# State-space layer of a graph network: convolution taps read from PSUM by halves, gates beside the convolution, channel transposes inside the chunk loop

## The chip, the cores and the metric

The kernel runs on one core of a Trainium2 chip. The metric is device time in microseconds, and a kernel is judged by the median of its runs. The engines are called PE (TensorE: matmuls and transposes), VectorE (DVE), ScalarE (ACT), GpSimd (POOL) and SyncE (SP, transfers). Each works through its own list of instructions in order, and they wait for each other on semaphores.

## What is computed

The whole program is a network of four layers on 2048 tokens of 128 features. Each layer is a graph step and a feed-forward step. The change touches the feed-forward step of the first layer alone, a Mamba-2 block:

```python
zxbcdt = x @ W_in                                   # x is the normed input, 2048 x 128
z, xBC, dt = split(zxbcdt, [256, 640])              # gates, channels (x 256, B 64, C 64), time steps
xp = pad(xBC, 3 rows in front)
conv = conv_b + sum(xp[k:k + L, :] * conv_w[:, k] for k in range(4))
xBC = silu(conv)
xh, B, C = split(xBC)
dt = softplus(dt + dt_bias); A = -exp(A_log)
# 16 chunks of 128 tokens, 4 heads of 64
dA = dt * A;  A_cum = cumsum(dA, inside a chunk);  Lmat = exp(segsum(dA))
xdt = xh * dt
Y_diag = (C @ B.T * Lmat) @ xdt                     # inside a chunk
states = B.T @ (exp(A_cum[-1] - A_cum) * xdt)       # of a chunk, 64 x 256
h = h * exp(A_cum[-1]) + states                     # carried from chunk to chunk
Y_off = (C @ h_before) * exp(A_cum)
Y = (Y_diag + Y_off + xh * D) * silu(z)
out = rmsnorm(Y) * norm_w @ W_out @ W_lin + b_lin   # added to x
```

## The kernel before

Line numbers are those of the kernel before. Everything is on the chip in float32. `XT` holds the normed input transposed, features on partitions. `ps` is the whole of PSUM, eight banks of 512 columns. `arena` is one big tile in which each layer lays out its own tensors with `lay`, at offsets given by hand, so that tensors with disjoint lifetimes share memory. The order on each engine is the order of the code, and all semaphores are written by hand.

**Convolution.** The 384 channels are three thirds of 128, worked in the order `CONV_ORDER` = 2 (B and C), 0, 1 (the 256 channels of x). For each third PE makes four blocks of 512 tokens with channels on partitions (L685). ScalarE reads every block twice (L1242, L1243): a copy into `raw` in SBUF, and an Identity with scale and bias into `conv[m]`, which is the last tap. VectorE adds the other three taps over all 2048 tokens, each from `raw` at another offset (`convolve`, L1596). ScalarE then applies Silu to each third (L1256). Between the triples of taps VectorE does the small operations of softplus; after the third triple it takes the cumulative sums that PE has made (L693, L694) and derives the decays' arguments (L1631 to L1634, `acum_ready`).

**Gates and channel transposes.** For each chunk PE makes the gate product z (L700, one token tile, 256 columns), which ScalarE reads with Silu into `sz` (L1259), and, five chunks later in the same list, the transposes of the three channel thirds into token order (L709, L710), which VectorE copies into `xs` (L1637). All sixteen chunks are done before the loop begins. The rows that feed PE's row transposes (`rowin`, L485, GpSimd) lie where `conv_x[0]` lies, and GpSimd waits for `xs_ps` = 16 before it writes the first.

**Chunk loop.** For chunk c PE does in this order: `rows(c + 1)`, that is four transposes of `rowin` (L722) and the product G = B C (L724); the state product of chunk c (L734); `WARM` = 6 filler matmuls on a constant operand, whose results are overwritten (L739); the four Y products inside the chunk (L742); the Y-from-state product (L747). ScalarE makes the exponentials from the row transposes (L1273), VectorE weighs them with G (`weigh`, L1644, releases `M_ready`), carries the state (L1656, and L1658, the addition of the state product, which releases `h_ready`), and forms Y in four operations (L1663 to L1667, `y_done`). GpSimd makes xdt, xdd and the skip term (L498 to L501, `xdt_ready`) and the row input of chunk c + 2.

There are also three runs of filler matmuls outside the loop (`keep_busy`: 40 at L689, 14 at L704, 16 ahead of the norm). The addition of `blin` to `x` (L1638) stands between the last copy of `xs` and the loop.

## Time and profile before

| | us |
|---|---|
| median of 3 runs | 1515.55 (1515.19 to 1520.32) |
| the profiled execution | 1516.2 |
| its span | 1514.5 |
| PE, VectorE, ScalarE, GpSimd busy in the span | 1292.5, 1236.0, 1003.0, 687.2 |
| state-space layer, from its first convolution matmul to its last Y operation | 85.0 to 215.4 |

How to read the rows further down. A table by stage has, for each stretch of time, its length, then the busy time and the number of instructions of PE, PE's weight loads (PEld), DVE, ACT and POOL, then the granted clock of PE as a share of its full speed, the share of the DMA engines and the GB/s. A timeline row is: start, duration, engine, line, operation, what is written and what is read, how many instructions were merged, and in brackets the idle time of the engine just before and what ended it. A chain row is: start, duration, and the piece of work that everything after it waited for. All times in microseconds from the start of the span, except durations that are said to be in nanoseconds.

### The profile page before, as it was taken

The page shows a single profiled execution, that of the slowest core. Times are in us where ns is not written, and L with a number is a line of the kernel's source. Part 1 is how long each engine was busy: PE and PEld are TensorE (multiplying, and loading weights), DVE is VectorE, ACT ScalarE, POOL GpSimd, SP SyncE. Part 2 cuts the span into 40 slices and gives each one's busy share as a digit, 9 for nine tenths or more (in the row PEclk, how much of TensorE's full clock was granted, in tenths as well). Part 3 has the DMA queues.
Part 4 walks back from the last instruction along what each step waited for, and adds up shares of the span by engine and source line. Part 5 has one row for each costly group of instructions (what it writes and reads, how often), then busy time and mean ns, then how long its engine had stood idle before and what let it go on. Part 6 is the DMA issues. An engine that isn't in the chain of part 4 may idle for free.

```text
span 1514.5 us, 18325 instructions
## 1 busy us (share of the span) xinstructions
PE 1292.5 (85%) x6733; PEld 695.4 (46%) x6733; DVE 1236.0 (82%) x2291; ACT 1003.0 (66%) x1228; POOL 687.2 (45%) x266
## 2 busy tenths in 40 slices
PE   5888997888899979999799877777777789977996
PEld 4445665778577647776445411111211122222443
DVE  6865667898533485678888799999999999999898
ACT  2073336666433334443655599999999999999995
POOL 0002630000000000000600089999999999999996
PEclk9997999999899999999999899999999999999997
DMA  9500000000000000000000252322222232220000
GB/s 379 202 15 0 1 1 29 2 2 1 1 1 1 1 1 0 1 1 1 0 1 1 53 195 84 111 103 93 111 111 85 110 111 97 99 111 1 0 1 28
DMA packets 19792, 81.22 MB, mean 54 GB/s; under 512 B 5371, under 2 KB 9347, under 8 KB 10627
## 3 DMA queue, kind: packets, MB, share of 16 engines
q1 hardware_dynamic: 18838, 73.76, 13.4%
q10 hardware_dynamic: 864, 6.29, 1.0%
q8 instruction: 53, 0.87, 0.2%
q14 instruction: 37, 0.30, 0.1%
HBM read 76.47 MB, written 1.47 MB: 51 GB/s over the span
## 4 chain that ended last, share of the span: by engine, by line
issue 50%; DVE 24%; PE 20%; ACT 4%; DMA 1%; POOL 1%; DVEq 0%; POOLq 0%; ACTq 0%
DVE mask L2118 16%; PE ps L824 4%; PE ps L1128 4%; PE ps L739 2%; PE ps L635 1%; PE ps L1117 1%; DVE arena L1596 1%; PE ps L742 1%; PE ps L1035 1%; DMA arena<-in_adjT 1%; PE ps L747 1%; PE ps L734 1%; DVE mask L1542 1%; PE ps L700 1%; PE ps L1102 1%
## 5 line engine op out<-in xcount | busy, mean ns | idle before, releaser
L2118 DVE SCALAR_TENSOR_TENSOR mask<-ps,w_Wt,mask 128x1024 f32<-128x1024 f32 x426 | 508.1, 1271 | 1.5 <-PE ps L1022 1.5
L1430 ACT ACTIVATE ps<-ps,wstep 128x1024 f32<-128x1024 f32 x486 | 495.6, 1107 | 11.2 <-PE ps L1022 8.1
L1022 PE MATMUL ps<-arena,seld 96*128 96x512 bf16 x972 | 291.1, 385 | 77.2 <-ACT ps L1430 73.2
L545 POOL TENSOR_SCALAR arena<-arena,w_Wt 128x2048 f32<-128x2048 f32 x50 | 271.6, 5433 | 4.9
L508 POOL PARTITION_ALL_REDUCE arena<-arena x2 | 0.7, 372 | 516.0 <-DVE arena L1703 516.0
L824 PE MATMUL ps<-arena,xn 128*128 128x195 bf16 (+1 forms) x768 | 184.8, 275 | 30.2 <-DVE XT L1760 22.5
L1022 PEld LDWEIGHTS ps<-arena,seld 96*128 96x128 bf16 x972 | 64.9, 98 | 275.5 <-ACT ps L1430 249.1
L1022 PE MATMUL ps<-arena,selx 96*128 96x512 bf16 x544 | 163.6, 384 | 30.1 <-DVE mask L2118 27.1
L1326 ACT ACTIVATE xn<-arena 128x1024 bf16<-128x1024 f32 (+1 forms) x128 | 118.6, 933 | 59.0 <-PE ps L824 58.8
L824 PE MATMUL ps<-arena,XT 128*128 128x195 bf16 (+1 forms) x640 | 154.6, 283 | 0.0
L539 POOL TENSOR_TENSOR arena<-arena,mask 128x2048 f32<-128x2048 f32 x25 | 113.2, 4527 | 3.7
L824 PEld LDWEIGHTS ps<-arena,xn 128*128 128x128 bf16 x768 | 75.9, 99 | 62.8 <-DVE XT L1760 31.6
L1022 PEld LDWEIGHTS ps<-arena,selx 96*128 96x128 bf16 x544 | 40.3, 98 | 132.7 <-DVE mask L2118 103.2
L1363 ACT ACTIVATE arena<-ps,w_b1c 128x512 f32<-128x512 f32 x64 | 44.0, 687 | 75.7 <-PE ps L847 72.6
L1930 DVE SCALAR_TENSOR_TENSOR x<-ps,arena,x 128x128 f32<-128x128 f32 x128 | 36.1, 344 | 70.2 <-PE ps L866 70.2
L1756 DVE TENSOR_TENSOR xn<-xn,mask 128x1024 bf16<-128x1024 bf16 (+1 forms) x128 | 71.0, 556 | 23.7 <-ACT xn L1326 22.1
L1391 ACT ACTIVATE arena<-ps,arena 128x512 f32<-128x512 f32 x64 | 44.0, 688 | 62.8 <-PE ps L936 62.7
L945 PEld LDWEIGHTS ps<-arena 128*128 128x128 f32 x512 | 67.0, 191 | 30.7 <-issue 28.2
L2034 DVE TENSOR_TENSOR arena<-arena,mask 128x512 f32<-128x512 f32 x64 | 44.0, 691 | 39.6 <-ACT arena L1391 39.1
L824 PEld LDWEIGHTS ps<-arena,XT 128*128 128x128 bf16 x640 | 62.2, 97 | 15.8
L945 PE MATMUL ps<-arena 128*128 128x129 f32 x512 | 67.8, 275 | 0.7 <-DVE arena L2034 0.7
L866 PEld LDWEIGHTS ps<-arena 128*128 128x128 f32 x512 | 61.7, 192 | 13.4 <-issue 12.9
(412 smaller groups left out, 2358.2 us busy)
## 6 DMA issues: line engine op xcount, KB each, us to landing
mask<-dif_dram SPq DMA_DIRECT2D x25, 1024.0 KB, 4.6
xn<-dif_dram SPq DMA_DIRECT2D x13, 1024.0 KB, 4.5
arena<-dif_dram SPq DMA_DIRECT2D x13, 1024.0 KB, 4.7
arena<-in_adjT SPq DMA_DIRECT2D x10, 1024.0 KB, 8.3
arena<-in_adjT ACTq DMA_DIRECT2D x6, 1024.0 KB, 14.1
arena<-arena SPq DMA_DIRECT2D x12, 128.0 KB, 2.6
x<-in_x SPq DMA_DIRECT2D x1, 1024.0 KB, 7.6
w_w1e<-in_w1e SPq DMA_DIRECT2D x1, 1024.0 KB
```

Source lines behind the costliest of these rows:

```text
L539: i = pool.tensor_tensor(pool_max, pool_max, row, ALU.add)
L545: pool.tensor_scalar(pool_max, pool_max, W["Wt"][:, 3, D - KP + k + 1:D - KP + k + 2], None, ALU.max).then_inc(pool_step_d, 1)
L824: m = mm(ps[:, bank, col:col + 3 * w1], M, a["XP"][h][:, jt, s, :, :].rearrange("p k c -> p (k c)"), start=(jt == 0 and (s == 0 or a["bank ...
L866: m = mm(ps[:, 4 + u % 2, i * D:(i + 1) * D], hT1[:, u % 4, k, i * P:(i + 1) * P], w2e[:, 2 * e + k, :], start=(k == 0), stop=(k == 1), sk ...
L945: m = mm(ps[:, 2 + 2 * (b % 2) + i // 2, i % 2 * (D + 1):(i % 2 + 1) * (D + 1)], Er[:, n % RE, i * P:(i + 1) * P], xn1[:, jt, :], start=(j ...
L1022: m = mm(ps[:, bank + b, :], sel.broadcast_to([3 * GF, P]), xg[:, g, c * BLK:(c + 1) * BLK], start=start, stop=True, skip_group_check=True)
L1128: m = mm(out[:, b * BLK:(b + 1) * BLK], diag(f, k), acc[:, f, cols][:, b * BLK:(b + 1) * BLK], start=start, stop=True, skip_group_check=True)
L1326: A(a["M1"][n % RING], a["row"][h][:, g:g + span], ACT.Relu, bias=a["steep"][:, h, jt:jt + 1], scale=STEEP).then_inc(a["step_act"], 1)
L1363: A(hT1[:, u % 4, k, :], ps[:, n % 4, :], ACT.Gelu, bias=W["b1c"][:, 2 * e + k:2 * e + k + 1]).then_inc(h1_ready, 1)
L1430: A(state, state, ACT.Relu, bias=wstep[:, f, d + 1:d + 2]).then_inc(chain_act, 1)
L1756: V.tensor_tensor(a["M1"][n % RING], a["M1"][n % RING], adjacent(n), ALU.min).then_inc(a["m1_ready"], 1)
L2118: V.scalar_tensor_tensor(dst, src, w, dst, ALU.add, ALU.max).then_inc(max_step, 1)
```

## The change

It has four parts.

1. **Taps.** ScalarE no longer copies the blocks into `raw`. VectorE reads the taps from PSUM itself, in two halves of 1024 tokens per third, in the order `TAPS`; a tap at a half's edge reads into the other half's banks, and the first columns, where the padding was zero, are left out (so a tap has 1021, 1022, 1023 or 1024 columns). Each tap waits for the one of the same half before it. `conv_done` now counts halves. The blocks of the last third are written to the banks of the first and wait for `conv_done` 2. The last two taps of the last third go behind the cumulative sums.
2. **Gates.** PE makes them in 8 groups of two chunks (`gated`, one bank each, three banks in turn), the first as soon as the first half of the second third is tapped. ScalarE applies Silu to a group of 512 columns: five groups before the first half of the last third, three before its second half.
3. **Channel transposes.** Those of chunks 0 and 1 stand before the loop; in the loop those of chunk c + 2 follow `rows(c + 1)` on PE, and VectorE copies them after it has weighed chunk c + 1. `conv_x[0]` moves to the end of `xs`, where each chunk of it is transposed before its place is overwritten.
4. **Order and fillers.** GpSimd makes the first two row inputs once `acum_ready` is set. The state product goes behind the fillers and behind the wait for `M_ready`, and shares a bank with G; `rows` also waits for `h_ready`. `WARM` is 2. The runs of fillers are ten ahead of the first channel transposes and none elsewhere in this layer after the norm. `blin` is added to `x` before the first tap.

On VectorE, at the first third of the convolution (xn is where its result lies), before:

```order
L1610 TENSOR_TENSOR arena<-arena 128x64
L1596 SCALAR_TENSOR_TENSOR xn<-arena,w_convw,xn 128x2048 x3
L1614 TENSOR_SCALAR arena<-arena 128x64
L1616 TENSOR_SCALAR arena<-arena 128x64
L1617 TENSOR_TENSOR arena<-arena 128x64
```

and now:

```order
L1638 TENSOR_TENSOR arena<-arena 128x64
L1640 TENSOR_TENSOR x<-x,w_blin 128x2048
L1621 SCALAR_TENSOR_TENSOR xn<-ps,w_convw,xn 128x1021
L1621 SCALAR_TENSOR_TENSOR xn<-ps,w_convw,xn 128x1022
L1621 SCALAR_TENSOR_TENSOR xn<-ps,w_convw,xn 128x1024
L1621 SCALAR_TENSOR_TENSOR xn<-ps,w_convw,xn 128x1023
L1621 SCALAR_TENSOR_TENSOR xn<-ps,w_convw,xn 128x1024 x2
L1644 TENSOR_SCALAR arena<-arena 128x64
```

Three operations have become six, and the addition of `blin` has come in ahead of them.

On PE, from the convolution matmuls to the first row transposes (w_win,XT of 256 columns are the gates; the 128x128 x2 and 128x64 with ident are the channel transposes), before, where the last three rows of the first piece go on for all chunks:

```order
L685 MATMUL ps<-XT,w_win 128x512 x12
L612 MATMUL ps<-mask 128x512 x40
L693 MATMUL ps<-arena,upper 128x64
L694 MATMUL ps<-arena,ones 128x64
L700 MATMUL ps<-w_win,XT 128x256 x5
L612 MATMUL ps<-mask 128x512 x14
L709 MATMUL ps<-ident,arena 128x128 x2
L710 MATMUL ps<-ident,xn 128x64
L700 MATMUL ps<-w_win,XT 128x256
```

and now:

```order
L682 MATMUL ps<-XT,w_win 128x512 x12
L690 MATMUL ps<-w_win,XT 128x256 x6
L701 MATMUL ps<-arena,upper 128x64
L702 MATMUL ps<-arena,ones 128x64
L690 MATMUL ps<-w_win,XT 128x256 x10
L609 MATMUL ps<-mask 128x512 x10
L714 MATMUL ps<-ident,arena 128x128 x2
L715 MATMUL ps<-ident,xn 128x64
L714 MATMUL ps<-ident,arena 128x128 x2
L715 MATMUL ps<-ident,xn 128x64
L730 MATMUL ps<-ident,arena 128x128 x4
```

All gates now stand ahead of the transposes, and two chunks' transposes lead straight to the row transposes.

On PE in the chunk loop, one chunk before:

```order
L722 MATMUL ps<-ident,arena 128x128 x4
L724 MATMUL ps<-arena,xn 128x128
L734 MATMUL ps<-arena 64x256
L739 MATMUL ps<-mask 128x512 x6
L742 MATMUL ps<-arena 128x64 x4
L747 MATMUL ps<-arena 128x256
```

and now:

```order
L730 MATMUL ps<-ident,arena 128x128 x4
L732 MATMUL ps<-arena,xn 128x128
L714 MATMUL ps<-ident,arena 128x128 x2
L715 MATMUL ps<-ident,xn 128x64
L744 MATMUL ps<-mask 128x512 x2
L747 MATMUL ps<-arena 64x256
L750 MATMUL ps<-arena 128x64 x4
L755 MATMUL ps<-arena 128x256
```

The channel transposes have come in, four fillers have gone, and the state product stands behind the fillers.

The diff, cut to its core:

```diff
-        raw = lay(2, KC - 1 + N, to=XS_END)
-        conv_x = [lay(N, to=ROWIN_AT), lay(N, to=MAMBA_END)]
+        conv_x = [lay(N, to=XS_END - N), lay(N, to=MAMBA_END)]
         conv = conv_x + [conv_bc]
         CONV_ORDER = (2, 0, 1)
-        RZ = 5
-        WARM = 6
+        RZ = 3
+        WARM = 2
+        HALF_N = N // 2
+        TAPS = ((0, 0), (0, 1), (1, 0), (0, 2), (1, 1), (1, 2))
+        Z_BESIDE = 5
...
             pool.wait_ge(x_ready, 1)
-            for k in range(2):
-                i = pool.memset(raw[:, k, 0:KC - 1], 0.0)
-            i.then_inc(consts, 1)
-            pin(pool.memset(Hst[:, 0, :], 0.0))
-            pool.wait_ge(decay_ready, 2)
-            pool.wait_ge(xs_ps, T)
+            pool.memset(Hst[:, 0, :], 0.0).then_inc(consts, 1)
+            pool.wait_ge(acum_ready, 1)
...
             rowin_of(0)
             rowin_of(1)
+            pool.wait_ge(decay_ready, 2)
...
+                    if u == 2:
+                        pe.wait_ge(conv_done, 2)
                     for b in range(NB):
-                        if u == 2:
-                            pe.wait_ge(raw_read, b + 1)
...
-                pe.wait_ge(raw_read, 2 * NB)
-                keep_busy(4, 40)
+                def gated(g):
+                    if g >= RZ:
+                        pe.wait_ge(z_read, g - RZ + 1)
+                    for k in range(2):
+                        i = mm(ps[:, 4 + g % RZ, k * DIN:(k + 1) * DIN], tok(2 * g + k), W["win"][:, 0:DIN],
+                               start=True, stop=True, skip_group_check=True)
+                    i.then_inc(z_ps, 1)
+                pe.wait_ge(conv_done, 3)
+                gated(0)
+                pe.wait_ge(conv_done, 4)
+                for g in range(1, RZ):
+                    gated(g)
                 pe.wait_ge(dA_ready, 1)
-                pe.wait_ge(raw_read, 3 * NB)
                 dA = small[:, 1, :]
-                mm(ps[:, 0, 0:T * NH], upper[:], dA, start=True, stop=True, skip_group_check=True)
-                mm(ps[:, 0, T * NH:2 * T * NH], ones[:], dA, start=True, stop=True, skip_group_check=True).then_inc(front_ps, 1)
-                for c in range(T + RZ - 1):
-                    if c < T:
-                        if c >= RZ:
-                            pe.wait_ge(z_read, c - RZ + 1)
-                        mm(ps[:, 1 + c % RZ, 0:DIN], tok(c), W["win"][:, 0:DIN], start=True, stop=True).then_inc(z_ps, 1)
-                    if c >= RZ - 1:
-                        e = c - RZ + 1
-                        if e == 0:
-                            keep_busy(7, 14)
-                        pe.wait_ge(silu_done, 3)
-                        if e >= 2:
-                            pe.wait_ge(xs_ready, e - 1)
-                        for k in range(2):
-                            tr(ps[:, 6 + e % 2, k * P:(k + 1) * P], conv_x[k][:, e * P:(e + 1) * P], ident[:])
-                        tr(ps[:, 6 + e % 2, DIN:XB], BT[:, e * P:(e + 1) * P], ident[0:DST, 0:DST]).then_inc(xs_ps, 1)
+                mm(ps[:, 7, 0:T * NH], upper[:], dA, start=True, stop=True, skip_group_check=True)
+                mm(ps[:, 7, T * NH:2 * T * NH], ones[:], dA, start=True, stop=True, skip_group_check=True).then_inc(front_ps, 1)
+                for g in range(RZ, T // 2):
+                    gated(g)
                 pe.wait_ge(acum_ready, 1)
+                keep_busy(7, 10)
+                def channels(e):
+                    if e >= 2:
+                        pe.wait_ge(xs_ready, e - 1)
+                    pe.wait_ge(silu_done, 3 if e < T // 2 else 4)
+                    for k in range(2):
+                        tr(ps[:, 2 + e % 2, k * P:(k + 1) * P], conv_x[k][:, e * P:(e + 1) * P], ident[:])
+                    tr(ps[:, 2 + e % 2, DIN:XB], BT[:, e * P:(e + 1) * P], ident[0:DST, 0:DST]).then_inc(xs_ps, 1)
+                pe.wait_ge(conv_done, 6)
+                channels(0)
+                channels(1)
                 pe.wait_ge(ct_in, 16)
-                pe.wait_ge(z_read, T)
-                pe.wait_ge(xs_ready, T)
+                pe.wait_ge(z_read, T // 2)
...
                     pe.wait_ge(rowin_ready, c + 1)
                     if c >= 2:
                         pe.wait_ge(M_ready, c - 1)
+                        pe.wait_ge(h_ready, c - 1)
...
                 for c in range(T):
                     if c + 1 < T:
                         rows(c + 1)
-                    pe.wait_ge(xdt_ready, c + 1)
-                    if c >= 2:
-                        pe.wait_ge(h_ready, c - 1)
-                    mm(ps[0:DST, 6 + c % 2, 0:DIN], xs[:, c, DIN:XB], xdd[:, c % 2, :], start=True, stop=True).then_inc(s_ps, 1)
+                    if c + 2 < T:
+                        channels(c + 2)
                     if c >= 2:
                         pe.wait_ge(y_done, c - 1)
                     for i in range(WARM):
                         mm(ps[:, 4 + c % 2, :], mask[:, 0, 0:P], mask[:, 0, 0:BLK], start=True, stop=True, skip_group_check=True)
+                    pe.wait_ge(xdt_ready, c + 1)
                     pe.wait_ge(M_ready, c + 1)
+                    mm(ps[0:DST, 6 + c % 2, 0:DIN], xs[:, c, DIN:XB], xdd[:, c % 2, :],
+                       start=True, stop=True, skip_group_check=True).then_inc(s_ps, 1)
                     for h in range(NH):
                         mm(ps[:, 4 + c % 2, h * HD:(h + 1) * HD], EM[:, c % 2, h, :], xdt[:, c % 2, h * HD:(h + 1) * HD],
                            start=True, stop=True, skip_group_check=True)
...
-                    if u == 2:
-                        act.wait_ge(conv_done, 1)
                     for b in range(NB):
                         act.wait_ge(raw_ps, u * NB + b + 1)
-                        A(raw[:, u % 2, KC - 1 + b * BLK:KC - 1 + (b + 1) * BLK], ps[:, 4 * (u % 2) + b, :], ACT.Copy)
                         A(conv[m][:, b * BLK:(b + 1) * BLK], ps[:, 4 * (u % 2) + b, :], ACT.Identity,
                           bias=W["convb"][:, m:m + 1], scale=W["convw"][:, m, KC - 1:KC]).then_inc(raw_read, 1)
...
-                for u, m in enumerate(CONV_ORDER):
-                    act.wait_ge(conv_done, u + 1)
-                    A(conv[m], conv[m], ACT.Silu).then_inc(silu_done, 1)
-                for c in range(T):
-                    act.wait_ge(z_ps, c + 1)
-                    A(sz[:, c, :], ps[:, 1 + c % RZ, 0:DIN], ACT.Silu).then_inc(z_read, 1)
+                def silu(u, part, done):
+                    act.wait_ge(conv_done, done)
+                    v = conv[CONV_ORDER[u]][:, part]
+                    A(v, v, ACT.Silu).then_inc(silu_done, 1)
+                def gate(g):
+                    act.wait_ge(z_ps, g + 1)
+                    A(sz[:, 2 * g:2 * g + 2, :].rearrange("p c n -> p (c n)"), ps[:, 4 + g % RZ, :], ACT.Silu).then_inc(z_read, 1)
+                silu(0, slice(0, N), 2)
+                silu(1, slice(0, N), 4)
+                for g in range(Z_BESIDE):
+                    gate(g)
+                silu(2, slice(0, HALF_N), 5)
+                for g in range(Z_BESIDE, T // 2):
+                    gate(g)
+                silu(2, slice(HALF_N, N), 6)
                 act.wait_ge(acum_ready, 1)
                 A(small[:, 6:8, :], small[:, 6:8, :], ACT.Exp).then_inc(decay_ready, 1)
                 A(small[:, 8, :], small[:, 9, :], ACT.Exp).then_inc(decay_ready, 1)
...
-                def convolve(u):
+                tapped = {}
+                def convolve(u, taps=TAPS):
                     m = CONV_ORDER[u]
-                    dve.wait_ge(raw_read, (u + 1) * NB)
-                    for k in range(KC - 1):
-                        i = V.scalar_tensor_tensor(conv[m], raw[:, u % 2, k:k + N], W["convw"][:, m, k:k + 1], conv[m],
-                                                   ALU.mult, ALU.add)
+                    raw = ps[:, 4 * (u % 2):4 * (u % 2) + 4, :].rearrange("p b n -> p (b n)")
+                    for h, k in taps:
+                        back = KC - 1 - k
+                        lo, hi = max(h * HALF_N, back), (h + 1) * HALF_N
+                        if k == 0:
+                            dve.wait_ge(raw_read, u * NB + 2 * h + 2)
+                        else:
+                            dve.wait_ge(dve_step, tapped[u, h, k - 1])
+                        i = V.scalar_tensor_tensor(conv[m][:, lo:hi], raw[:, lo - back:hi - back], W["convw"][:, m, k:k + 1],
+                                                   conv[m][:, lo:hi], ALU.mult, ALU.add)
                         if k < KC - 2:
-                            din(i)
-                    i.then_inc(conv_done, 1)
+                            steps["dve"] += 1
+                            tapped[u, h, k] = steps["dve"]
+                            i.then_inc(dve_step, 1)
+                        else:
+                            i.then_inc(conv_done, 1)
...
+                dve.wait_ge(xn_act, XN_ACT[1] + T // 3)
+                din(V.tensor_tensor(x[:, :, :], x[:, :, :], W["blin"][:].unsqueeze(1).broadcast_to([P, T, D]), ALU.add))
                 dve.wait_ge(consts, 4)
                 convolve(0)
...
-                convolve(2)
+                convolve(2, TAPS[:4])
...
                 V.tensor_tensor(v[6], v[7], v[9], ALU.subtract).then_inc(acum_ready, 1)
-                for c in range(T):
-                    dve.wait_ge(xs_ps, c + 1)
-                    V.tensor_copy(xs[:, c, :], ps[:, 6 + c % 2, 0:XB]).then_inc(xs_ready, 1)
-                din(V.tensor_tensor(x[:, :, :], x[:, :, :], W["blin"][:].unsqueeze(1).broadcast_to([P, T, D]), ALU.add))
+                convolve(2, TAPS[4:])
+                def channels(e):
+                    dve.wait_ge(xs_ps, e + 1)
+                    V.tensor_copy(xs[:, e, :], ps[:, 2 + e % 2, 0:XB]).then_inc(xs_ready, 1)
+                channels(0)
+                channels(1)
                 dve.wait_ge(decay_ready, 2)
...
-                                    ps[:, 2 + c % 2, 0:P].unsqueeze(1).broadcast_to([P, NH, P]), ALU.mult).then_inc(M_ready, 1)
+                                    ps[:, 6 + c % 2, DIN:DIN + P].unsqueeze(1).broadcast_to([P, NH, P]), ALU.mult).then_inc(M_ready, 1)
...
                         weigh(c + 1)
+                    if c + 2 < T:
+                        channels(c + 2)
                     dve.wait_ge(y_ps, c + 1)
```

## Rows read from the trace of the kernel before

**Rows 1.** Busy time by stage of the state-space layer.

```profile
115.87:136.00 20.13, 18.06 (x73) 11.07 (x70) 8.33 (x20) 9.24 (x20) 0.16 (x1) 0.83 0.00 0
136.00:147.19 11.19, 8.84 (x28) 5.33 (x28) 5.32 (x6) 2.29 (x8) 9.63 (x10) 0.54 0.00 0
147.19:213.60 66.41, 66.36 (x357) 40.93 (x356) 44.23 (x103) 23.66 (x86) 37.56 (x54) 1.00 0.00 1
```

**Rows 2.** Timeline of VectorE, convolution to the start of the loop.

```profile
92.06 7.13 DVE L1596 SCALAR_TENSOR_TENSOR xn<-arena,w_convw,xn 128x2048 f32<-128x2048 f32 x3 [6.19 <-ACT xn L1243]
...
108.71 7.13 DVE L1596 SCALAR_TENSOR_TENSOR arena<-arena,w_convw 128x2048 f32<-128x2048 f32 x3
...
116.36 0.23 DVE L1634 TENSOR_TENSOR arena<-arena 128x64 f32<-128x64 f32 x1
...
136.10 2.93 DVE L1638 TENSOR_TENSOR x<-x,w_blin 128x2048 f32<-128x2048 f32 x1
```

**Rows 3.** Instructions of one line: VectorE's maxima in a later layer.

```profile
L2118 DVE SCALAR_TENSOR_TENSOR mask<-ps,w_Wt,mask x426: 1265/1269/1284, 867.9 to 1378.4; 128x1024 f32<-128x1024 f32 x142
```

**Rows 4.** Timeline of ScalarE, convolution to the start of the loop.

```profile
88.22 0.60 ACT L1242 ACTIVATE arena<-ps 128x512 f32<-128x512 f32 x1 [0.44 <-PE ps L685]
88.72 0.77 ACT L1243 ACTIVATE xn<-ps,w_convb,w_convw 128x512 f32<-128x512 f32 x1
...
115.87 1.91 ACT L1256 ACTIVATE arena<-arena 128x2048 f32<-128x2048 f32 x1 [6.14 <-DVE arena L1596]
...
133.09 1.28 ACT L1261 ACT_TABLE_LOAD   x1
...
138.16 1.15 ACT L1273 ACTIVATE arena<-ps,arena 128x128 f32<-128x128 f32 x4 [3.31 <-PE ps L722]
```

**Rows 5.** Timeline of PE, gates and channel transposes before the loop.

```profile
127.74 0.70 PE L700 MATMUL ps<-w_win,XT 128*128 128x256 f32 x2
128.28 0.38 PE L709 MATMUL ps<-ident,arena 128*128 128x128 f32 x2
...
128.79 0.70 PE L700 MATMUL ps<-w_win,XT 128*128 128x256 f32 x2
```

**Rows 6.** Chain of waits, start-up of the chunk loop, GpSimd.

```profile
135.84 4.09 POOL arena L485 x2
...
141.34 0.62 POOL arena L501
```

**Rows 7.** Chain of waits, one chunk of the steady loop.

```profile
196.15 0.63 PE ps L747 x2
196.78 0.59 PE ps L722 x4
197.37 0.41 PE ps L724 x2
197.78 0.57 PE ps L734 x2
198.36 1.40 PE ps L739 x6
199.76 0.84 PE ps L742 x8
```

**Rows 8.** Timeline of VectorE, a channel copy, then a steady chunk.

```profile
128.90 0.49 DVE L1637 COPY arena<-ps 128x320 f32<-128x320 f32 x1 [0.56 <-PE ps L710]
...
196.82 0.42 DVE L1663 TENSOR_TENSOR arena<-ps,arena 128x256 f32<-128x256 f32 x1 [1.27 <-PE ps L747]
...
198.98 0.41 DVE L1658 TENSOR_TENSOR arena<-arena,ps 64x256 f32<-64x256 f32 x1
199.32 0.67 DVE L1644 TENSOR_TENSOR arena<-arena,ps 128x512 f32<-128x512 f32 x1
```

**Rows 9.** Chain of waits, chunk 0, PE.

```profile
143.12 2.67 PE ps L739 x6
...
147.26 0.63 PE ps L747 x2
```

8 lines of the change are left out of this document (3 added, 5 removed).

## The prediction

> **What bounds the kernel now.** The table of stages comes first, then the chain of waits inside each stage, then the timelines of single engines. The change touches the state-space layer alone, so the rest of the span (before 85 us and after 213.6 us) is taken to stay as it is. In the layer there are three stretches [rows 1]: from the end of the convolution to 136 us, in which no engine but PE is busy for more than half of 20.13 us (DVE 8.33, ACT 9.24, POOL 0.16); a start-up to 147.19 us, in which POOL is busy for 9.63 of 11.19 us; and the chunk loop, in which PE is busy for 66.36 of 66.41 us and DVE for 44.23.
>
> The chain says what ends last in each. Up to 116 us it runs through VectorE's taps: three triples of 7.13 us, from 92.06 to 115.84 us, with 2.4 us of small operations between them [rows 2]. Then the Silu of the last third, 1.91 us [rows 4]. Then PE, which alternates one gate matmul pair and three channel transposes for each of 16 chunks, 1.05 us a chunk at full clock [rows 5]. Then POOL's two row inputs, 4.09 us, which lie in the memory of `conv_x[0]` and so could not start before the last transpose, and the weights of chunk 0, ending at 141.95 us [rows 6]. In the steady loop the chain is PE and nothing else [rows 7]: 0.63 + 0.59 + 0.41 + 0.57 + 1.40 + 0.84 = 4.44 us a chunk, of which 1.40 us are six filler matmuls. VectorE sits idle for 1.27 us in each chunk [rows 8].
>
> **The convolution.** Twelve ScalarE copies into `raw` go, 0.60 us each [rows 4]. What this gives is an earlier first tap. The second block of the first third reaches ScalarE at 88.22 us, and its Identity takes 0.77 us, so the first half is readable at 89.0 us, where before the taps began at 92.06 after 6.19 us of idle time [rows 2, 4]. The addition of `blin` to `x` moves into that idle time; at 136.10 us it took 2.93 us [rows 2]. From 85.8 it ends at 88.7: nothing, and 3 us if that cover were missing. At its old place it lay under the row inputs, so leaving it gives nothing there either.
>
> The taps become 18 of half size. No row shows this tap from PSUM; the nearest is the same operation with one PSUM and one SBUF source and 1024 columns, 1.269 us [rows 3]. Where an operation waits for the one just before it I take 1.31 us, else 1.20 (an estimate: 1.269 and a little for the wait, or less its overlap). Six operations for a third: 1.31 + 3 x 1.20 + 1.31 + 1.27 = 7.5 us, 0.4 more than 7.13. The lower bound is no loss, the upper 6 x 1.31 = 7.9. Walked through: first third 89.0 to 96.5; small operations 1.5; second third 98.0 to 105.5; small ones 0.9; four taps to 111.4; the sums up to `acum_ready` 0.8, to 112.2; the last two taps to 114.8 us. The convolution ends 1.0 us earlier, between 2.1 earlier and 0.2 later by the bounds. A new wait: the last third's matmuls reuse the banks of the first and stand behind `conv_done` 2, at 96.5. Nothing that is due is queued behind it on PE; ScalarE has them read by 101 us (104 at the low clock), VectorE wants them at 106.4.
>
> **Between convolution and loop.** Here lies most of the gain. The gates (0.54 us a chunk at full clock [rows 5]) go beside the taps in 8 groups of two chunks. After `conv_done` 4 at 105.5 us PE has two groups, the cumulative sums, five groups and ten fillers: 2.2 + 0.5 + 5.3 + 2.3 (0.23 each, from 1.40 for six [rows 7]) = 10.3, hence 115.8 us. ScalarE keeps up (about 0.6 us a group, as for 512 columns in [rows 4]), ends the last half of Silu at 115.8, loads the table in 1.28 us [rows 4] and has the decays at 117.6. Fourteen of sixteen channel transposes and copies leave for the loop. POOL's row inputs wait for `acum_ready` alone and run from 112.2 to 116.3 if they again take 4.09 us [rows 6].
>
> Chunk 0 then goes by PE: from 115.8, two sets of channel transposes 1.04, two `rows` 2.02, one more set 0.52, two fillers 0.47 give 119.8 us. The other waits end at the same place: after the decays exponentials 1.15 [rows 4] and weighing 0.67 [rows 8] give 119.5; POOL's weights, 2.0 us after the decays (139.93 to 141.95 before [rows 6]), give 119.6. State product 0.57 and Y products 0.84 follow, so the first Y-from-state product starts at 121.2 us. It started at 147.26 [rows 9]. PE will idle between its groups here and the clock is not full throughout before [rows 1], so I take 0.7 us more, 121.9: **25.3 us less**. All groups and fillers at the low clock would cost 10 us more; the lower bound of the taps 1 us less.
>
> **The loop.** Four of six fillers go: 1.40 to 0.47 us. Three transposes come in for chunk c + 2: 0.51 us beside gate matmuls [rows 5]; four `rows` transposes take 0.59 [rows 7], which would put three at 0.44. I take 0.52, since the set is the same. The state product goes behind the fillers and the wait for `M_ready`; its 0.57 us stay. PE: 0.63 + 0.59 + 0.41 + 0.52 + 0.47 + 0.57 + 0.84 = 4.03, say 4.05 us. Who waits for the moved product is VectorE's state addition. Counted from the start of a Y-from-state product (196.15 before), VectorE begins the Y operations at 0.7 (196.82) and is free for the addition at 2.9 (before, it began it at 198.98) [rows 7, 8]; the state product lands at 3.3; addition, weighing and the new copy (0.49 us [rows 8]) end at about 4.75, and the next Y-from-state product lands at 4.76. VectorE is just in time with 3.6 us of work in 4.05, and at its next addition has 0.4 us of room again, so PE stays the bound. POOL is busy for 37.56 of the loop's 66.41 us [rows 1] and is not late.
>
> Thirteen chunks gain 0.39 us each, the last two, with no transposes to do, 0.92 each: 5.0 + 1.9 = **6.9 us less**. With transposes at 0.44 it is 8; with everything that comes in exposed on VectorE it is nothing.
>
> **Sum.** The profiled execution took 1516.2 us (span 1514.5), 0.65 above the median of 1515.55. 1516.2 - 25.3 - 6.9 = 1484.0; the median of the runs may lie half a microsecond lower. Forecast 1484 us.
>
> **Clock, and a rule against this change.** The stretch to 136 us, most of it gate matmuls and channel transposes in turn, had a mean of 0.83, so part of it was low [rows 1]; the same alternation, without a filler, went at full pace at 127.7 us [rows 5]. In the start-up, where PE had mostly row transposes with gaps, the mean was 0.54 [rows 1]. The new loop has a third of the fillers and nearly twice the transposes, but no gaps. The Trainium skill, page "TensorE: Matmul & The Clock Gate", Part 4 (PE-mode transpose), says that transposes do not count as PE work for the clock. By that rule the loop would lose its clock, the first rival below; the trace agrees with it in the start-up, and the alternation at full clock speaks for enough other work beside them.
>
> **Rivals.** *The whole loop at the low clock.* At it six fillers took 2.67 us for 1.40 [rows 7, 9], 1.9 times. The new loop of 58.8 us becomes 112: +53, 1537 us, slower than before. A chunk costs 3.65 more, so it decides from 9 of 16 chunks on. For it: two thirds of the fillers gone. Against: PE busy without pause, and the alternation in [rows 5]. 5%.
>
> *The loop starts at the low clock and recovers*, as before, where the start-up was low. Just ahead of chunk 0 stand 17 transposes with little else. Three chunks at +3.65 give 1495 us. 15%.
>
> *VectorE takes PE's place in the loop.* The copy and the later state product cost what the fillers give: the front's gain alone, 1491 us. For: VectorE arrives within 0.1 us of PE. Against: 0.4 us of room at the addition. 7%.
>
> *The taps from PSUM do not do what they say*: reads that stall against PE's and ScalarE's use of the same memory, double tap time, +20 us, 1504 to 1510 us. Against it stand the operations of [rows 3], the slowest at 1.284 us while PE was writing. 3%.
>
> **How the numbers follow.** The forecast has 70%, its own range 1480 to 1489 us. The range 1480 to 1496 takes in the rivals at 1491 and 1495; it leaves out the low-clock loop, the slow taps and surprises. A change is told from none by about 0.5%, 7.6 us. Up to 1508 is faster: 0.70 + 0.15 + 0.07 = 0.92. Within, for the slow taps: 0.03. Slower, the low-clock loop: 0.05.
>
> **What the changed profile would show.** First tap near 89 us and 18 taps of 1.2 to 1.3 us; gate activations of 512 columns before the last half of the Silu; row inputs from 112 us; the first Y-from-state product near 122; 4.05 us a chunk with PE in the chain throughout and granted clock 1.00; the last product some 32 us earlier. Wrong would be a clock under 0.9 over the loop, a chain that goes through VectorE's addition or copy there, taps above 1.35 us, or PE not ready for the first channel transposes by 118 us.

## The result, and the profile after

| | before | after |
|---|---|---|
| median, us | 1517.93 (1515.19 to 1522.45, 4 runs) | 1494.18 (1492.58 to 1494.62, 4 runs) |
| the profiled execution | 1516.2 | 1492.58 |
| first Y-from-state product | 147.26 | 122.28 |
| the last one | 212.93 | 185.42 |

The ratio is 0.9839, with a 95% interval from 0.9809 to 0.9868: faster, and inside the stated range of 1480 to 1496 us, but 10 us above the forecast of 1484 and outside the 1480 to 1489 that the forecast had as its own. The line numbers in this part are those of the changed kernel unless a sentence says otherwise.

Some executions of the kernels tried below are some 45 us longer at a mean clock of about 0.94, and those that were profiled have PE at low clock through the whole chunk loop; how many did so stands with each, and the medians given for experiments 2, 6, 9 and 12 leave them out.

The table by stage of the changed kernel, for the way from the end of the convolution to the first Y-from-state product, and for the loop (columns as in [rows 1]):

```profile
114.82:122.28 7.46, 7.46 (x43) 4.45 (x40) 3.48 (x6) 5.07 (x13) 4.29 (x7) 1.00 0.01 2
122.28:185.70 63.42, 63.42 (x335) 38.18 (x335) 49.82 (x117) 23.59 (x86) 38.79 (x56) 1.00 0.00 1
```

Two stages of 31.3 us in [rows 1] have become one of 7.5, without a pause on PE and at full clock. VectorE went from 44.23 us in the loop to 49.82, PE is still busy all the time.

VectorE's timeline, the answer to [rows 2]:

```profile
85.92 2.28 DVE L1640 TENSOR_TENSOR x<-x,w_blin 128x2048 f32<-128x2048 f32 x1
89.21 7.49 DVE L1621 SCALAR_TENSOR_TENSOR xn<-ps,w_convw,xn 128x1021 f32<-128x1021 f32 x6 [1.00 <-ACT xn L1248]
...
112.22 2.60 DVE L1621 SCALAR_TENSOR_TENSOR arena<-ps,w_convw,arena 128x1024 f32<-128x1024 f32 x2
```

A third of six taps from PSUM takes 7.49 us against 7.13 for three whole ones from SBUF. The addition of `blin` fits ahead of the first tap, and takes 2.28 us there instead of 2.93.

PE's timeline from the blocks of the last third to chunk 0:

```profile
96.75 6.69 PE L682 MATMUL ps<-XT,w_win 128*128 128x512 f32 x8 [2.83 <-DVE xn L1621]
...
105.71 1.99 PE L690 MATMUL ps<-w_win,XT 128*128 128x256 f32 x8 [1.38 <-DVE arena L1621]
...
109.82 4.58 PE L690 MATMUL ps<-w_win,XT 128*128 128x256 f32 x20 [1.72 <-ACT arena L1268]
114.24 2.32 PE L609 MATMUL ps<-mask 128*128 128x512 bf16 x10
116.40 0.38 PE L714 MATMUL ps<-ident,arena 128*128 128x128 f32 x2
```

The last of its pauses, 1.72 us, ends the front's chain of waits on ScalarE. ScalarE could not take the first gate group before it had read the last blocks of the convolution and applied Silu to two whole thirds:

```profile
105.57 1.91 ACT xn L1263
107.48 1.80 ACT arena L1263
109.28 0.49 ACT arena L1268
```

From 109.82 us on PE sets the time to the first Y-from-state product. VectorE's taps, which end at 114.82 us, are not in this chain. The granted clock was 1.00 from 105 us on, so the pauses of 1.38 and 1.72 us ahead of gate matmuls did not lower it; after the 2.83 us at 96.75 it was 0.50 until 102 us.

GpSimd's row inputs, the answer to [rows 6]:

```profile
112.39 2.04 POOL L481 TENSOR_TENSOR arena<-negtri,arena 128x512 f32<-128x512 f32 x2 [37.96 <-DVE arena L1664]
```

The two row inputs took 2.04 us together, half of the 4.09 that the prediction used.

The chain of waits for one chunk of the steady loop, the answer to [rows 7]:

```profile
144.04 0.63 PE ps L755 x2
144.67 0.59 PE ps L730 x4
145.26 0.42 PE ps L732 x2
145.67 0.37 PE ps L714 x2
146.05 0.20 PE ps L715
146.25 0.54 PE ps L744 x2
146.79 0.58 PE ps L747 x2
147.36 1.03 PE ps L750 x8
148.40 0.63 PE ps L755 x2
```

4.35 us a chunk, where the prediction had 4.05. The step that stands out is L750, the four Y products: 1.03 us, and 0.84 before. The timeline of PE's weight loads in the changed kernel shows what has been added (idle time of the loading side in brackets):

```profile
142.36 0.19 PEld L747 LDWEIGHTS ps<-arena 128*64 128x64 f32 x2 [0.42 <-issue]
142.94 0.97 PEld L750 LDWEIGHTS ps<-arena 128*128 128x128 f32 x8 [0.39 <-issue]
```

The same view of the kernel before, at its fillers (L739) and Y products (L742):

```profile
202.73 0.98 PEld L739 LDWEIGHTS ps<-mask 128*128 128x128 bf16 x6 [0.39 <-issue]
203.83 1.08 PEld L742 LDWEIGHTS ps<-arena 128*128 128x128 f32 x8
```

Before, the first Y weights were loaded under the last filler. Now the state product (L747) stands in between, the loading side is idle for 0.39 us under it, and the first load starts at 142.94 us, when the Y products do.

Behind the layer the code is unchanged, yet of the 27.5 us gained at the last Y-from-state product 23.6 are left at the end of the span (1514.5 - 1490.9). Two places hold it. One is an attention stretch of some 3 us (342 to 345 us) at half clock, 1.6 us longer. The other is the experts' gate matmuls, here by their line, in the changed kernel:

```profile
L845 PE MATMUL ps<-w_wg,XT x32: 360/362/381, 371.2 to 377.9; 128*128 128x8 f32 x32
```

and in the kernel before:

```profile
L837 PE MATMUL ps<-w_wg,XT x32: 256/256/362, 397.2 to 401.7; 128*128 128x8 f32 x32
```

The first to the last start are 6.7 us apart against 4.5, 2.2 more, and the transposes beside them are a little slower. In both cases the granted clock in the stretch differs, not the work. The attention stretch follows a pause of PE of 2.04 us, which ends at 341.24 us.

### The profile page after: what moved, and what is told of

Read it like the earlier page. It is cut to its first block, busy times and chain, and to the rows that moved or that the text cites. A ratio compares the mean times of both kernels' runs of the same rounds, so it can differ in the third digit from the quotient of the medians.

```text
span 1490.9 us, 18096 instructions
## 1 busy us (share of the span) xinstructions
PE 1271.2 (85%) x6625; PEld 684.4 (46%) x6625; DVE 1235.6 (83%) x2300; ACT 995.7 (67%) x1209; POOL 684.2 (46%) x264
## 3 DMA queue, kind: packets, MB, share of 16 engines
q1 hardware_dynamic: 18838, 73.76, 13.7%
## 4 chain that ended last, share of the span: by engine, by line
issue 50%; DVE 23%; PE 20%; ACT 4%; DMA 1%; POOL 1%; DVEq 0%; ACTq 0%; POOLq 0%
DVE mask L2154 16%; PE ps L832 4%; PE ps L1136 4%; PE ps L632 1%; PE ps L1125 1%; PE ps L1030 1%; PE ps L750 1%; PE ps L1043 1%; DMA arena<-in_adjT 1%; PE ps L755 1%; PE ps L682 1%; PE ps L730 1%; PE ps L747 1%; DVE mask L1559 1%; PE ps L744 1%
## 5 line engine op out<-in xcount | busy, mean ns | idle before, releaser
L832 PEld LDWEIGHTS ps<-arena,xn 128*128 128x128 bf16 x768 | 76.5, 100 | 62.5 <-DVE XT L1796 31.3
```

The costliest lines, as they stand in the source:

```text
L832: m = mm(ps[:, bank, col:col + 3 * w1], M, a["XP"][h][:, jt, s, :, :].rearrange("p k c -> p (k c)"), start=(jt == 0 and (s == 0 or a["bank ...
```

## Experiments

Three questions: why is a chunk 4.35 us and not 4.05; what is each part of the change worth; and does the loop hold its clock by itself. The kernel before ran again in each of the three rounds, with medians of 1518.56 (experiments 1 to 4), 1519.94 (5 to 8) and 1521.48 us (9 to 12); the changed kernel did not, so differences of 2 or 3 us from its 1494.18 are not resolved, and the ratios are the safer comparison.

**1. The state product ahead of the fillers.**

```diff
+                    pe.wait_ge(xdt_ready, c + 1)
+                    pe.wait_ge(M_ready, c + 1)
+                    mm(ps[0:DST, 6 + c % 2, 0:DIN], xs[:, c, DIN:XB], xdd[:, c % 2, :], ...).then_inc(s_ps, 1)
                     if c >= 2:
                         pe.wait_ge(y_done, c - 1)
                     for i in range(WARM):
                         mm(ps[:, 4 + c % 2, :], mask[:, 0, 0:P], mask[:, 0, 0:BLK], ...)
-                    pe.wait_ge(xdt_ready, c + 1)
-                    pe.wait_ge(M_ready, c + 1)
-                    mm(ps[0:DST, 6 + c % 2, 0:DIN], xs[:, c, DIN:XB], xdd[:, c % 2, :], ...).then_inc(s_ps, 1)
```

> The changed kernel with the state product ahead of the two fillers again (waits with it), all else as changed. Theory A, the order: the first weight load of the Y products found cover under the fillers before, and has none behind the state product now. Then a chunk goes from 4.35 to about 4.15 us, the Y products from 1.03 to 0.84, and the total falls by 3 us. Theory B, the number: two fillers are too few to cover anything, whatever the order. Then a chunk stays at 4.35 us.

1488.3 us (1487.75 to 1490.37, 4 runs), ratio 0.9792 [0.9764, 0.9819]. The chain of waits, from the state product (L742) through fillers (L747) and Y products (L749):

```profile
140.87 0.57 PE ps L742 x2
141.44 0.54 PE ps L747 x2
141.98 0.84 PE ps L749 x8
142.82 0.63 PE ps L754 x2
```

The loading side starts on the Y weights 0.22 us ahead of the Y products, which begin at 141.82 in the timeline of the same chunk:

```profile
141.60 1.08 PEld L749 LDWEIGHTS ps<-arena 128*128 128x128 f32 x8
```

The Y products are back at 0.84 and the chunk takes 4.15 us. So the order of two adjacent pieces of work decides whether 0.2 us of weight load is covered: 15 x 0.2 = 3 us. The total fell by more, 5.9 us between the medians and 4.4 between the profiled executions; in the profiles 2.8 us of it are there at the last Y-from-state product, and the rest came behind the layer, where the code is the same. This is a version that beats both kernels, and its four executions all kept the clock.

**2. No fillers** (`WARM = 0`).

> The changed kernel with WARM = 0, no fillers in the chunk loop. If fillers are only time on the critical path: 0.54 us a chunk less, 3.81 us, 8 us less in total, granted clock 1.00 in the loop. If the clock needs them (the rule on transposes): the granted clock falls inside the loop, a chunk takes up to 1.9 times 3.8 us, up to 50 us more in total.

1482.21, 1485.54 and 1486.41 us, and one of 1530.74 at a mean clock of 0.939; median of the first three 1485.54, ratio 0.9766 [0.9731, 0.98]. In the profile a chunk takes 3.80 us and the chain of waits has gone over to VectorE:

```profile
145.14 0.67 DVE arena L1678
...
148.94 0.67 DVE arena L1678
```

From one weighing (L1678) to the next it is 3.80 us. That does not make VectorE alone the limit: PE is busy for 5.00 of 5.00 us from 145 to 150 us, and its own work without the two fillers, 4.35 - 0.54, is 3.81. VectorE is busy for 4.86 of the same 5 us. Both engines are full, so fewer fillers have nothing more to give. One execution in four lost the clock. The profiled one lost it too, but only at its last chunk, after a pause:

```profile
176.73 0.62 PE L747 MATMUL ps<-arena 128*64 128x256 f32 x2 [0.93 <-POOL arena L498]
```

The granted clock was 1.00 to 176 us and 0.50 from 178 us on.

**3. The kernel before with two fillers instead of six** (`WARM = 2`).

> The kernel before with WARM = 2, the filler part of the change alone. If PE bounds the loop there: a chunk from 4.44 to 3.55 us, 14 us less, about 1504 us where before is 1517. If VectorE takes over (3.2 us of work and its waits): 3.7 to 4.0 us, 7 to 11 less. If the clock needs the fillers: the granted clock falls and the total rises.

Ten executions from 1505.2 to 1539.59 us, median 1519.21, ratio 0.9964 [0.9926, 1.0003]. The ratio takes the seven fastest together. The time goes with the mean clock: 0.972 in the fastest, 0.946 in the slowest. The table by stage of the profiled one (1511.24 us) has the low clock at the start of its loop:

```profile
147.00:155.00 8.00, 8.00 (x32) 4.87 (x32) 3.90 (x10) 1.82 (x8) 3.56 (x5) 0.66 0.01 2
```

The start-up of the kernel before enters its loop at low clock [rows 1, 9], and so did this one. With six fillers it is back at full clock by the Y-from-state product at 147.26 us [rows 9]. With two it was back between 151 and 153 us in this execution, and the longer times suggest a later return in others, which were not profiled. Once it was back, a chunk took 3.58 us (156.92 to 160.50) for the 4.44 with six. Over all executions four fillers fewer are worth little or nothing on the old start-up, where 7 to 14 us were expected. The gain from dropping them depends on the start-up that the rest of the change rebuilds.

**4. More cover ahead of the experts** (`keep_busy` of 56 instead of 40 matmuls ahead of their transposes), for the 2 us lost there.

> The changed kernel with 56 instead of 40 fillers ahead of the norm transposes of the expert layer, which lies far behind the change. Theory: the 3.7 us that the change gives back behind the state-space layer are granted clock, above all the expert gate matmuls, 4.84 us before and 6.99 after, which follow 3.4 us of idle PE. With the idle time covered the clock stays full there: gate matmuls about 3.9 us, transposes about 2.9, 3 to 4 us less in total. Rival: they are spread waits that have nothing to do with the clock; then nothing changes beyond 1 us.

1494.18 us (1491.49 to 1496.15), ratio 0.9832 [0.9798, 0.9866]: the same. In its profile the gate matmuls have 256 ns as the shortest and 361 as the median, and the first and the last start are 5.3 us apart, not 6.7: 1.4 of the 2.2 us came back there, and the total shows nothing of it.

**5. The kernel before with `blin` added ahead of the first tap.**

```diff
+                dve.wait_ge(xn_act, XN_ACT[1] + T // 3)
+                din(V.tensor_tensor(x[:, :, :], x[:, :, :], W["blin"][:]..., ALU.add))
                 dve.wait_ge(consts, 4)
                 convolve(0)
...
-                din(V.tensor_tensor(x[:, :, :], x[:, :, :], W["blin"][:]..., ALU.add))
```

> The kernel before, with one part of the change alone: the addition of blin to x stands ahead of the first tap instead of between the last channel copy and the loop. The prediction held that its place is worth nothing there, as it lies under GpSimd's two row inputs. Theory A (VectorE's addition slows GpSimd): the two row inputs took 4.09 us beside it, 1.05 us each elsewhere in the same kernel, so now 2.1 for both, the start-up is 2.0 us shorter, 1516.6 us. Theory B (the prediction's): the row inputs take 4.09 us by themselves there, and nothing changes, 1518.5 us. The row inputs' duration in the profile decides; the median may not be able to.

1520.06 us (1512.74 to 1526.75, 12 runs), ratio 1.0004 [0.9984, 1.0025]; a gain of 2 us would be 0.9987, inside the interval. The chain of waits has the piece that decides:

```profile
140.31 2.04 POOL arena L485 x2
```

2.04 us for the same two operations that took 4.09 [rows 6]: GpSimd was slowed by VectorE's addition beside it. The profiled execution, 1525.85 us, also shows where the kernel before may get its scatter of 9 us from:

```profile
125.00:136.00 11.00, 11.00 (x31) 6.76 (x30) 2.95 (x6) 2.06 (x7) 0.00 (x0) 0.50 0.00 0
...
147.00:160.00 13.00, 13.00 (x47) 7.79 (x46) 4.85 (x12) 2.76 (x11) 4.03 (x6) 0.62 0.00 1
160.00:180.00 20.00, 19.89 (x109) 12.66 (x109) 13.38 (x31) 7.05 (x26) 13.36 (x20) 1.00 0.00 1
```

Here the gates and transposes from 125 to 136 us ran at low clock, and the loop was back at full clock only by 157 us; in the profile of the kernel before the alternation was at full pace at 127.7 us [rows 5] and the loop by 147 us [rows 9]. Those are two profiles; that the other executions scatter by the same thing is not shown. PE paused here too, for 1.37 us ahead of its first row transposes at 141.50: the clock was 1.00 up to 143 us, and 0.50 from 146 on.

**6. All channel transposes ahead of the loop** (the third part undone: `channels(e)` for all sixteen chunks in both lists, none in the loop).

> The changed kernel with the third part undone: all sixteen sets of channel transposes and copies stand before the loop, one behind the other. Theory A (PE's work is only moved, and PE sets the pace at both places): the fourteen sets cost 0.52 to 0.58 us each before the loop, thirteen of them on the way to the first Y-from-state product (+7.2 us, 129.5 us), and the loop has 0.58 us less in fourteen chunks (-8 us): 3.77 us a chunk, in all 0 to -1 us, 1493.5 us. Theory B (the copies hold VectorE up in the changed loop, so that taking them out gives more than PE's transposes): under 3.6 us a chunk, 1490 us. Theory C (transposes without matmuls between them lose PE's clock): the granted clock falls in the 8 us of transposes and the first chunks run at low clock, 3.65 us more each: 1500 to 1505 us.

Four executions from 1489.39 to 1494.7 us, two at 1538.5 and 1547.63 with mean clocks of 0.939 and 0.934; median of the four 1492.65, ratio 0.9814 [0.9795, 0.9834]. In the profile (1489.39 us) a chunk takes 3.78 us, the first Y-from-state product starts at 129.36 (7.1 later), and the transposes kept the clock:

```profile
116.00:125.00 9.00, 8.92 (x46) 4.88 (x45) 7.28 (x15) 1.83 (x4) 1.79 (x3) 1.00 0.01 2
```

So moving the transposes into the loop gains nothing by itself: PE has the same work at either place. Whether it helps the clock is open. Without it two of six executions were long, with it none of the 22 of the changed kernel and of experiments 1, 4, 7 and 8, but one of four in experiment 2, one of five in 9 and in 12 and all five in 11, which have it too. The Trainium skill, page "TensorE: Matmul & The Clock Gate", Part 4 (PE-mode transpose), says that transposes do not count as PE work for the clock; this row, 9 us of nothing but transposes at 1.00, does not show it. The two long executions may, but they were not profiled.

**7. State product first, one filler a chunk** (experiment 1 with `WARM = 1`).

> The changed kernel with the state product and its two waits ahead of the fillers, and one filler per chunk instead of two. The chunk was 4.15 us with two fillers in that order, at 0.27 us a filler. Theory A (PE still the bound): 3.88 us a chunk, 1484.3 us. Theory B (VectorE the bound): with no filler in the old order the chunk was 3.80 us with VectorE in the chain; the state addition's wait on VectorE is shorter here, so at most 0.1 us above that. Theory C (one filler is too little for the clock): some executions 20 to 45 us longer, at a mean granted clock of 0.95 or less, as one of four without fillers.

1489.41 us (1485.03 to 1490.07, 4 runs), ratio 0.9789 [0.9769, 0.9808]: no better than with two. The chain has a chunk of 3.93 us with the filler (L747) at 0.32:

```profile
133.13 0.63 PE ps L754 x2
...
135.33 0.58 PE ps L742 x2
135.91 0.32 PE ps L747
136.23 0.84 PE ps L749 x8
137.06 0.63 PE ps L754 x2
```

That is 0.22 us less than 4.15, 3.3 us over the loop. The profiled execution, the slowest of the four, gave it away ahead of the loop: the clock was 0.50 from 108 to 114 us, over the gates, and chunk 0's transposes began at 119.79 instead of 116.40.

**8. Six fillers in the changed kernel** (`WARM = 6`).

> The changed kernel with six filler matmuls per chunk, as before. Theory A (a filler costs its time on PE, 0.21 to 0.27 us): four more in each of sixteen chunks, +13.6 to +17 us in the loop, 1508 to 1511 us. Theory B (the fillers also keep the clock behind the layer, where 3.9 us of the gain were lost): 3.9 us less than that, 1504 to 1507 us, with the experts' gate matmuls at 256 ns.

1505.15 us (1502.62 to 1510.1, 6 runs), ratio 0.9899 [0.9881, 0.9917], 11.0 above the changed kernel (9 by the ratios). The chunk takes 5.21 us, so that the last Y-from-state product starts 13.7 us later. The rest came back behind the layer: the experts' gate matmuls ran at 256 ns (362 in the changed kernel). Four fillers cost 0.215 us each and chunk.

**9. State product first, and six fillers ahead of the first gate group** (`keep_busy(4, 6)` behind the wait for `conv_done` 3).

> The changed kernel with the state product ahead of two fillers (1488.3 us alone), and six more filler matmuls ahead of the first gate group, in PE's idle time between the last third's blocks and conv_done 4. Theory A (the low-clock stretch in the front, which lay at 97 to 102, 105 to 109 or 108 to 114 us in four profiles of kernels with the same front, comes from PE's idle time there): the gates behind 105.5 us all run at full clock, the transposes of chunk 0 start at 116.3 us or before in the profile, and the median is 1 to 2 us lower, 1487 us, with less scatter. Theory B (the fillers do not move the dip, and push the first gate group back): no gain, 1488 to 1490 us.

1488.26, 1488.32, 1490.87 and 1491.24 us, and one of 1540.06 at 0.938; median of the four 1489.6, ratio 0.9794 [0.9773, 0.9816]. Nothing is gained, as theory B has it. The profile is of the long execution; PE's timeline has a pause ahead of its first state product:

```profile
114.33 2.32 PE L609 MATMUL ps<-mask 128*128 128x512 bf16 x9
...
121.36 0.75 PE L743 MATMUL ps<-arena 128*64 128x256 f32 x2 [1.02 <-POOL arena L498]
122.05 1.03 PE L748 MATMUL ps<-mask 128*128 128x512 bf16 x2
```

The six fillers did what theory A wanted of them: the granted clock was 1.00 from 102 to 120 us, over all the gates. What neither theory had is what follows from it. The taps ended at 116.50 us, 1.7 later than in the changed kernel, because the first one began later (90.88 for 89.21; the clock was 0.50 from 85 to 90 us). PE came to its ten fillers (L609) at 114.33 all the same, 2.2 us ahead of the taps' end; in the profiles of the changed kernel and of experiments 1, 2, 4 and 8 it came 0.6 to 1.1 us ahead of it. So it was through with the transposes before the decays and GpSimd's weights were there, had nothing else left, and waited 1.02 us. Right behind the pause two fillers take 1.03 us (0.54 at full clock), and the loop stayed low to its end. Whether the four short executions had no such pause is not known, as they were not profiled.

**10. The gates behind the convolution** (the second part undone: cumulative sums where they were, all eight groups behind `conv_done` 6).

> The changed kernel with the second part undone: the cumulative sums keep their place, and all eight gate groups wait for the end of the convolution (conv_done 6, 114.8 us). Theory A (the gates beside the taps are worth what they take on PE): 8 groups of 1.07 us from 114.9 us, then the ten fillers, so that chunk 0's transposes start at 125.7 instead of 116.4 us, +9.3 us, 1503.5 us. Theory B (ScalarE decides: gates, the last half of the Silu, table load and decays stand in a row behind the convolution): the decays end near 127.5 us instead of 117.6, +10 us, 1504 us, with ScalarE or VectorE in the chain of chunk 0. Theory C (the gates were hidden anyway, since the decays' path sets the start): under 3 us.

1502.77 us (1501.29 to 1506.99, 5 runs), ratio 0.9879 [0.9857, 0.99], 8.6 above the changed kernel (6 by the ratios), for the 9.3 of theory A. In the chain of waits of the profiled execution, the longest of the five (1506.99 us), the gates stand in one piece behind the last tap:

```profile
118.92 9.81 PE ps L690 x32
```

From the last tap to the first Y-from-state product it is 17.7 us, and 7.46 in the changed kernel. It is PE's time, as theory A has it; the decays' path does not show in the chain. Of the 9.81 us some 2.5 are clock, since a group took 0.92 us at full clock in the changed kernel (4.58 for five) and eight would take 7.3. PE had paused for 7.10 us ahead of the gates, and the granted clock was 0.50 from 112 to 124 us. Then, with gate matmuls still running, it came back, and the loop ran at 1.00.

**11. GpSimd's first row inputs behind the decays**, the wait that stood there before, alone.

```diff
             pool.wait_ge(acum_ready, 1)
+            pool.wait_ge(decay_ready, 2)
             def rowin_of(c):
```

> The changed kernel with GpSimd's first two row inputs behind the decays again (the wait that stood there before), everything else as changed. Theory A (the early row inputs are on no critical path but GpSimd's own): they take 1.05 us each from 117.6 us, the weights of chunk 0 end at 121.7 instead of 119.6 us, the first Y-from-state product is 2 to 3 us later, 1496.5 us. Theory B (something else has room there, so that only part shows): 0 to 1 us, 1494.5 us.

**1546.76 us** (1545.3 to 1551.18, 5 runs), ratio 1.0173 [1.0152, 1.0195]: slower than the kernel before, 52.6 us above the changed one, and so in every execution, at mean clocks of 0.931 to 0.937. Neither theory had it. The timeline of PE in the profiled one shows the pause, 1.55 us, at the place where two microseconds were expected:

```profile
123.11 0.63 PE L731 MATMUL ps<-ident,arena 128*128 128x128 f32 x4 [1.55 <-POOL arena L482]
```

and the table by stage what follows:

```profile
120.00:123.00 3.00, 1.57 (x9) 0.83 (x7) 0.98 (x2) 1.74 (x4) 1.07 (x2) 1.00 0.00 0
123.00:126.00 3.00, 2.89 (x12) 2.02 (x12) 0.99 (x2) 1.71 (x7) 2.92 (x5) 0.64 0.00 0
...
210.00:230.00 20.00, 19.67 (x59) 10.70 (x59) 8.69 (x21) 4.62 (x18) 7.45 (x11) 0.50 0.00 0
```

PE is busy for 19.67 of 20 us and still at the low level (1.2 GHz), 90 us after the pause. A chunk takes 7.73 us: from 177.38 to 185.12 in the chain of waits.

```profile
177.38 1.15 PE ps L756 x2
...
185.12 1.15 PE ps L756 x2
```

**12. Experiment 9 with one filler a chunk.**

> As the kernel with the state product first and six fillers ahead of the first gate group, with one filler a chunk instead of two. Theory A (one filler a chunk was not faster, 1489.4 us, only because its front lost 3.3 us at low clock in the profile, with 3.93 us a chunk in the loop against 4.15): with the cover the front keeps its clock and 1484 to 1485 us come out. Theory B (the loop's saving is given back behind the layer whatever the front does): 1488 to 1489 us, with the experts' gate matmuls at the low clock.

1485.37, 1485.44, 1485.5 and 1486.99 us, and one of 1535.54 at 0.939; median of the four 1485.47, ratio 0.9769 [0.9749, 0.9789]. Four executions lie at or just above theory A's 1484 to 1485. The fifth shows the price, a chance of losing the clock, so that experiment 1's kernel is the one I would keep, though four executions of it without a loss do not exclude a chance like this one. The long one, which was profiled, has the same pause as in 9, 1.02 us ahead of the first state product, and PE was again 2.2 us ahead of the taps' end when it came to its ten fillers (116.51 and 118.69):

```profile
123.55 0.76 PE L743 MATMUL ps<-arena 128*64 128x256 f32 x2 [1.02 <-POOL arena L498]
```

The profiles of the changed kernel and of experiments 1, 2, 4, 6, 7, 8 and 10, all at full clock in the loop, have no pause of PE longer than 0.16 us between chunk 0's transposes and the first chunks. Those of 9, 11 and 12, all at low clock, have one of 1.02 to 1.55 us. Experiment 11, one wait apart from the changed kernel, makes the pause the likely cause; in 9 and 12 it goes with the loss in one profile each. The place seems to count and not the length alone: ahead of gate matmuls 1.38 and 1.72 us cost nothing in the changed kernel, and in experiment 10 the clock that was low after 7.10 us was back before the loop.

## Why the prediction was right, and where it was not

The forecast was 8.6 us below the profiled execution: 0.3 in the front, 4.4 in the loop, 3.9 behind the layer. That the median lies in the stated range is in part luck: the range went up to 1496 us to take in two rivals, VectorE in PE's place at 1491 and a loop that starts at low clock at 1495, and neither happened. What filled their room were two errors of size that the prediction did not allow for. The way and the greater part of the change, the 25 us ahead of the loop, came as argued.

- **The convolution**: right. First tap 89.21 (89.0), 7.49 us a third (7.5), `acum_ready` 112.3 (112.2), end 114.82 (114.8). Reading from PSUM and halving together cost 0.36 us a third (7.49 for 7.13); no run separates them. As the chain of waits goes through ScalarE and PE, the 1.0 us that the convolution ends earlier is not what set the start of the loop.
- **The wait for `conv_done` 2**: right, with the low-clock variant: the last block was read by 104.3 us.
- **Between convolution and loop**: -25.0 us for -25.3. Chunk 0's transposes began at 116.40, not 115.8, and the 0.7 us allowed for idle time and clock just covered that. "ScalarE keeps up" was wrong: the Silus of two whole thirds stood ahead of the gate groups, PE waited 1.72 us for it at 109.82, and that wait is in the chain. The row inputs took half the time and were finished at 114.43, 3.0 us before PE's first row transposes (117.48), so this miss did not matter. Experiment 10 puts 8.6 us of the gain on the gates beside the taps (6 by the ratios).
- **`blin`**: "leaving it gives nothing there either" was wrong as to GpSimd. Beside it the two row inputs took 4.09 us, alone 2.04 (experiment 5). By the chain of waits some 2 us of the start-up lay there, which the prediction gave to the moved transposes; the total of experiment 5 does not show them.
- **The loop: this step failed in its size**, -2.5 us for -6.9. The Y products were taken at 0.84 us from a row where fillers stood ahead of them. Behind the state product they took 1.03 (0.20 more, shown by experiment 1). The two fillers took 0.54, not 0.47, since the first in a row costs more than a further one, and the transposes 0.57, not 0.52. Together 0.30 us a chunk in 15 chunks: 4.4 us.
- **VectorE arrives in time**: right at 4.35 us a chunk, with a wait for PE at each addition. At 4.05 it was not tested; at 3.80 (experiment 2) both engines were full, VectorE for some 3.7 us a chunk where 3.6 were counted.
- **The rest of the span stays as it is**: wrong by 3.9 us, all of it in unchanged code that ran at a lower clock. In the profiles the experts' gate matmuls have a median of 256 ns in the kernel before and in experiments 2, 6 and 8, and of 361 or 362 in the changed kernel and in all the others. That goes with no part of the change that I can name, and in the kernel before it is 256 in one profile while experiments 3 and 5, which differ from it only far ahead, have 361. What sets it stays open; in experiment 4 sixteen more fillers ahead of them won back 1.4 us there and nothing in the total.
- **Rivals.** The low-clock loop, given 5% and 1537 us, did not happen in the changed kernel, but it is real: 1530 to 1551 us wherever an execution was long. In the three profiles that show it, it followed a pause ahead of the loop, and not, as argued, too few fillers in a loop without pauses; for the long executions of 2 and 6, which were not profiled, that reason stays possible. In the profiles the changed loop kept whichever clock it started with, but for the last chunk of experiment 2. "The loop starts at the low clock and recovers" was right for the kernel before only: the changed loop, with one or two fillers and three transposes more, never recovered in a profile (9, 11, 12), while the loop of the kernel before did so with two (experiment 3). VectorE stood in the chain only without fillers, and there beside a full PE. Slow PSUM taps did not come.

The early row inputs, which the prediction counted as part of a chain and no more, keep PE from pausing ahead of chunk 0. Without them the change is a loss (experiment 11). The chain of chunk 0 by PE ends at 120.6 us and GpSimd's weights at 119.7, so in its profile the changed kernel had 0.9 us of room before PE would have waited for GpSimd. The old loop entered at low clock and recovered; the four fillers more that it had a chunk cost 0.215 us each in the changed loop, 13.7 us in all (experiment 8).

## What to carry to other kernels

Read the duration of a step together with what stands ahead of it on PE: a weight load that fillers covered can lie open behind a short matmul, and swapping two neighbours then gives it back. Where a loop runs with few fillers, look at the microseconds ahead of it: let PE reach its first chunk last, with work up to the moment, since one pause there can cost the clock for the whole loop. Making PE quicker ahead of that point can bring such a pause about, as in experiment 9. And where a gain shrinks in code that nothing touched, compare the granted clock of the same lines before looking for a cause in the change.

## What the runs showed of the hardware

- The granted clock of the changed loop had two steady states with PE busy in both: 3.8 to 4.35 us a chunk at 1.00, and 7.0 to 7.7 at 0.50, kept for over 100 us after one pause of 1.02 to 1.55 us (profiles of 9, 11 and 12). The loop of the kernel before, with no channel transposes, went back to full 5 us (kernel before) and 13 us (experiment 5) after its first state product began, and with two fillers instead of six some 8 us after it (experiment 3).
- A pause ahead of gate matmuls of 256 columns did less: none of the clock was lost after 1.38 and 1.72 us (changed kernel), and after 7.10 us it was back some 5 us into the gates (experiment 10).
- VectorE's addition and GpSimd's row inputs, all in SBUF, slowed each other: 4.09 us for two row inputs and 2.93 for the addition side by side, 2.04 and 2.28 apart. Beside taps that read PSUM the two row inputs took 2.04 us as well.
- A filler of 512 columns costs 0.32 us as the only one, 0.54 for two, and 0.21 for each further one.
